# Causal additive attention: block widths cut to what the rows may see, loops written out

### What is the reference?

```python
def _L2_attn_ref(x, W1, b1, w2, b2):
    h = x.shape[-1]
    f = jnp.einsum('bih,ha->bia', x, W1[:h])
    g = jnp.einsum('bjh,ha->bja', x, W1[h:])
    t = jnp.tanh(f[:, :, None, :] + g[:, None, :, :] + b1)
    scores = jnp.einsum('bija,a->bij', t, w2[:, 0]) + b2[0]
    flag = jnp.tril(jnp.ones((n_seq, n_seq), dtype=x.dtype), -1)[None, :, :]
    e = jnp.exp(scores) * flag
    denom = jnp.sum(e, axis=-1, keepdims=True) + 1e-10
    w = e / denom
    return jnp.einsum('bij,bjh->bih', w, x)
...
t = _to_tokens(x)                     # (4, 4096, 128)
t = t + _L2_attn_ref(_ln_t(t), ...)
```

### What was edited?

Each engine's walk over the blocks was a hardware loop of four blocks, with waits on values worked out in registers; it is now written out for all 32 blocks, with waits on constants, and the semaphores of the attention are cleared after each image. A block of 128 rows is 128 x (block + 1) columns wide. Up to 2048 columns it is one pass, above that two, split near the middle at a multiple of 512. Each tanh ends at the last column that its own 8 rows need; the rest of a buffer holds what was there, so all eight buffers are set to zero by GpSimd once an image. The bias of the tanh is read from `f_bias` directly and not from a copy. The mask is an affine select on the last 128 columns instead of a multiply over 512. Exp, transposes, copies and products have the block's width.

```diff
@@ -1053,51 +1061,28 @@
 
 
 
-        JB = L // T
-        passes = [(J, off, min(PASS, J * T - off)) for J in range(1, JB + 1) for off in range(0, J * T, PASS)]
-        NP1 = [len([x for x in passes if x[0] == J]) for J in range(1, JB + 1)]
-        TOT_P = 4 * sum(NP1)
-        TOT_B = 4 * sum(J * 4 for J in range(1, JB + 1)) // 4
-
-        def walk(e, b, run):
-
-            np_, nb_ = 0, 0
-            for J in range(1, JB + 1):
-                mine = [x for x in passes if x[0] == J]
-                settled(e)
-                with e.Fori(0, 4) as r:
-                    p0 = b * TOT_P + (r * len(mine) + np_)
-                    b0 = b * TOT_B + (r * J + nb_)
-                    run(J, r, b * 32 + (r + 4 * (J - 1)), [(off, N, p0 + i, b0 + off // T) for i, (_, off, N) in enumerate(mine)])
-                np_ += 4 * len(mine)
-                nb_ += 4 * J
-
...
+        class Pass:
+            def __init__(s, blk, off, N, index, bank, last):
+                s.blk, s.row0, s.off, s.N, s.index, s.bank, s.last = blk, P * blk, off, N, index, bank, last
+                s.first = off == 0
+                s.banks = [(x, off // T + x, min(T, N - x * T)) for x in range(-(-N // T))]
+
+            def width(s, u, c):
+
+                return min(s.N, s.row0 + I8 * (4 * c + u) + I8 - s.off)
+
+        passes, banks = [], 0
+        for blk in range(L // P):
+            seen = P * (blk + 1)
+            half = seen if seen <= PASS else T * -(-seen // (2 * T))
+            for off in range(0, seen, half):
+                N = min(half, seen - off)
+                passes.append(Pass(blk, off, N, len(passes), banks, off + N == seen))
+                banks += len(passes[-1].banks)
+
+        def since(e, s, n):
+            if n > 0:
+                e.wait_ge(s, n)
 
         def val(i, per=1, n=0):
             return i * per + (CR + n + 1)
@@ -1124,54 +1109,50 @@
             e.wait_ge(f_red, of(b, NCH - 1, NCH))
             e.wait_ge(g_rdy, of(b, NCH - 1, NCH))
 
-            def block_(J, r, blk, mine, prev):
-                for i, (off, N, p, bank) in enumerate(mine):
-                    if i:
-                        prev = (J, blk, mine[i - 1])
-                    e.wait_ge(e_done, val(p) - 1)
-                    for u in range(4):
-                        e.wait_ge(th_done, val(p, 16, 4 * u + 3))
-                        for x in range(N // T):
-                            for c in range(4):
-                                m = e.matmul(ps[32 * c:32 * c + 32, x, :], w2pick[:, u, :],
-                                             tanh[(4 * u + c) % NT][:, x * T:x * T + T], start=(u == 0), stop=(u == 3))
-                        m.then_inc(sc_mm, 1)
-                        if prev and u == 1:
-                            attend(*prev)
-                        if prev and u == 2 and i == 0:
-                            turn_out(prev[1])
-
-            def attend(J, blk, last):
-
-                off, N, p, bank = last
-                e.wait_ge(m_done, val(p))
-                for x in range(N // T + 1):
-                    if x < N // T:
-                        e.wait_ge(t_sb, val(bank + x) - (2 if off + x else 1))
-                        for y in range(4):
-                            a = x * T + y * P
-                            m = e.transpose(ps[:, 4 + (off // T + x) % 2, y * P:y * P + P], scores[:, a:a + P], ident[:, :])
-                        m.then_inc(t_ps, 1)
-                    if x >= 1:
-                        z = off // T + x - 1
-                        e.wait_ge(t_sb, val(bank + x - 1))
+            def attend(a):
+
+                e.wait_ge(m_done, a.index + 1)
+                n = len(a.banks)
+                for i in range(n + 1):
+                    if i < n:
+                        x, z, m = a.banks[i]
+                        since(e, t_sb, a.bank + x - (1 if z else 0))
+                        for y in range(m // P):
+                            at = x * T + y * P
+                            t = e.transpose(ps[:, 4 + z % 2, y * P:y * P + P], scores[:, at:at + P], ident[:, :])
+                        t.then_inc(t_ps, 1)
+                    if i >= 1:
+                        x, z, m = a.banks[i - 1]
+                        e.wait_ge(t_sb, a.bank + x + 1)
                         if z == 0:
-                            e.wait_ge(att_s, val(blk) - 1)
-                        for y in range(4):
-                            m = e.matmul(ps[:, 6, 0:P + 1], scoresT[:, (z % 4) * T + y * P:(z % 4) * T + y * P + P],
-                                         tok[:, 4 * z + y, :], start=(z == 0 and y == 0), stop=(z == J - 1 and y == 3))
-                        m.then_inc(o_mm, 1)
+                            since(e, att_s, a.blk)
+                        for y in range(m // P):
+                            o = e.matmul(ps[:, 6, 0:P + 1], scoresT[:, (z % 4) * T + y * P:(z % 4) * T + y * P + P],
+                                         tok[:, 4 * z + y, :], start=(z == 0 and y == 0), stop=(4 * z + y == a.blk))
+                        o.then_inc(o_mm, 1)
 
             def turn_out(blk):
 
-                e.wait_ge(att_s, val(blk))
+                e.wait_ge(att_s, blk + 1)
                 e.transpose(ps[:, 7, 0:P], att, ident[:, :]).then_inc(at_ps, 1)
 
-            def finish(prev):
-                attend(*prev)
-                turn_out(prev[1])
-
-            walk_ahead(e, b, block_, finish)
+            prev = None
+            for a in passes:
+                since(e, e_done, a.index)
+                for u in range(4):
+                    e.wait_ge(th_done, 16 * a.index + 4 * u + 4)
+                    for x, z, n in a.banks:
+                        for c in range(4):
+                            m = e.matmul(ps[32 * c:32 * c + 32, x, 0:n], w2pick[:, u, :],
+                                         tanh[(4 * u + c) % NT][:, x * T:x * T + n], start=(u == 0), stop=(u == 3))
+                    m.then_inc(sc_mm, 1)
+                    if prev and u == 1:
+                        attend(prev)
+                    if prev and prev.last and u == 2:
+                        turn_out(prev.blk)
+                prev = a
+            attend(prev)
+            turn_out(prev.blk)
 
         def act_attn(e, b):
             ln_act(e, b, cols(a_xn))
@@ -1187,30 +1168,25 @@
             e.wait_ge(g_rdy, of(b, NCH - 1, NCH))
             e.wait_ge(f_red, of(b, NCH - 1, NCH))
 
-            def block_(J, r, blk, mine, prev):
-                if prev:
-                    e.wait_ge(th_done, val(prev[2][2], 16, 15))
-                e.activation(row_bias[:, :], f_bias[:, ds(r * A16 + (J - 1) * 64, A16)], ACT.Copy).then_inc(rb_done, 1)
-                e.wait_ge(rb_done, val(blk))
-                for i, (off, N, p, bank) in enumerate(mine):
-                    if i:
-                        prev = (J, blk, mine[i - 1])
-                    for u in range(4):
-                        e.wait_ge(sc_mm, val(p, 4, u) - 2)
-                        for c in range(4):
-                            e.activation(tanh[(4 * u + c) % NT][:, 0:N], a_g[:, off:off + N], ACT.Tanh,
-                                         bias=row_bias[:, 4 * c + u:4 * c + u + 1]).then_inc(th_done, 1)
-                        if prev and u == 0:
-                            exp(prev)
-
-            def exp(prev):
-                off, N, p, bank = prev[2]
-                e.wait_ge(sc_mm, val(p, 4, 3))
-                e.wait_ge(t_ps, val(bank) - 1)
-                e.activation(scores[:, 0:N], ps[:, 0:N // T, :].rearrange("p a t -> p (a t)"), ACT.Exp,
+            def exp(a):
+                e.wait_ge(sc_mm, 4 * a.index + 4)
+                since(e, t_ps, a.bank)
+                e.activation(scores[:, 0:a.N], ps[:, 0:4, :].rearrange("p a t -> p (a t)")[:, 0:a.N], ACT.Exp,
                              bias=b2c[:, :]).then_inc(e_done, 1)
 
-            walk_ahead(e, b, block_, exp)
+            prev = None
+            e.wait_ge(cleared, 2)
+            for a in passes:
+                for u in range(4):
+                    since(e, sc_mm, 4 * a.index + u - 1)
+                    for c in range(4):
+                        n, f = a.width(u, c), A16 * a.blk + 4 * c + u
+                        e.activation(tanh[(4 * u + c) % NT][:, 0:n], a_g[:, a.off:a.off + n], ACT.Tanh,
+                                     bias=f_bias[:, f:f + 1]).then_inc(th_done, 1)
+                    if prev and u == 0:
+                        exp(prev)
+                prev = a
+            exp(prev)
 
         def dve_attn(e, b):
             ln_dve(e, b, cols(xT), cols(a_xn))
@@ -1226,38 +1202,39 @@
                 e.reduce_sum(f_bias[:, c * (T // I8):(c + 1) * (T // I8)], sel[:, c % 2, :].rearrange("p (a s) -> p a s", s=I8),
                              axis=mybir.AxisListType.X).then_inc(f_red, 1)
 
-            def block_(J, r, blk, mine):
-                for i, (off, N, p, bank) in enumerate(mine):
```

(72 more changed lines are left out.)

### What did one profiled run look like?

The page is one execution under the profiler, slowest core; times in us unless marked ns, Lnnn a source line. Parts: engine busy times, 40 slices in busy tenths (PEclk is TensorE's granted clock), DMA queues, the critical chain, the costliest instruction groups (busy, mean ns, idle before and its releaser), DMA issues. The chain is left out here.

```text
span 20130.4 us, 708368 instructions
## 1 busy us (share of the span) xinstructions
PE 16154.8 (80%) x314884; PEld 8223.1 (41%) x314884; DVE 12469.6 (62%) x15168; ACT 14277.2 (71%) x22263; POOL 11187.4 (56%) x5731
## 2 busy tenths in 40 slices
PE   8888888667888888766888888766788888866666
PEld 4554443223554444223454444322455444422232
DVE  8997886104997888201898788510599788810132
ACT  5666776996665777898666677799666577789732
POOL 6995895002995889000898689400499589800000
PEclk9999999888999999888999999888899999988877
DMA  1111221000111222000111122100111122200023
GB/s 52 58 57 42 62 69 39 0 0 27 60 58 40 63 66 67 2 0 9 54 59 48 54 62 67 29 0 0 38 58 58 39 65 67 57 0 0 22 88 113
DMA packets 491538, 881.29 MB, mean 44 GB/s; under 512 B 106272, under 2 KB 107944, under 8 KB 485040
## 3 DMA queue, kind: packets, MB, share of 16 engines
q1 hardware_dynamic: 488624, 837.99, 13.8%
HBM read 639.47 MB, written 30.41 MB: 33 GB/s over the span
## 5 line engine op out<-in xcount | busy, mean ns | idle before, releaser
L680 POOL TENSOR_TENSOR arena<-arena 128x1024 f32<-128x1024 f32 x4096 | 9578.2, 2370 | 816.9 <-DVE arena L578 364.6
L578 DVE TENSOR_TENSOR_SCAN arena<-arena,ps 128x512 f32<-128x512 f32 x7168 | 8730.4, 1265 | 1067.8 <-issue 431.6
L501 ACT ACTIVATE arena<-arena,na 128x512 f32<-128x512 f32 x8192 | 5673.8, 719 | 2356.2 <-DVE arena L578 2304.0
L367 PEld LDWEIGHTS ps<-arena 64*64 64x64 f32 x262144 | 4509.4, 142 | 4075.1 <-DVE arena L578 2121.3
L391 PE MATMUL ps<-arena,pair 128*64 128x512 f32 x16384 | 4916.5, 664 | 1054.8 <-DVE ypad L607 632.5
L367 PE MATMUL ps<-arena 64*64 64x64 f32 x262144 | 5081.3, 229 | 363.7 <-DVE arena L578 285.4
L1201 ACT ACTIVATE arena<-V,row_bias 128x2048 f32<-128x2048 f32 (+3 forms) x3072 | 4535.6, 1564 | 135.1 <-PE ps L1136 124.6
L1136 PE MATMUL ps<-arena,w2pick 128*32 128x512 f32 x18432 | 2578.0, 702 | 1501.9 <-ACT arena L1210 937.7
L1256 POOL TENSOR_TENSOR arena<-arena,before 128x512 f32<-128x512 f32 x128 | 148.3, 1159 | 5436.2 <-ACT arena L1210 5436.2
L1235 DVE COPY arena<-ps 128x512 f32<-128x512 f32 x576 | 384.3, 688 | 4075.9 <-PE ps L1153 4075.4
L1136 PEld LDWEIGHTS ps<-arena,w2pick 128*32 128x32 f32 x18432 | 602.6, 124 | 3213.6 <-issue 2145.3
(11 more groups left out here) (210 smaller groups left out, 10751.1 us busy)
## 6 DMA issues: line engine op xcount, KB each, us to landing
arena<-c_rows_dram SPq DMA_DIRECT2D x4096, 128.0 KB
arena<-arena SPq DMA_DIRECT2D x640, 256.0 KB
arena<-in_u_dram SPq DMA_DIRECT2D x64, 1024.0 KB, 7.4
xT<-residual_dram SPq DMA_DIRECT2D x12, 2048.0 KB, 7.8
residual_dram<-xT SPq DMA_DIRECT2D x8, 2048.0 KB, 6.3
xT<-in_xT_dram SPq DMA_DIRECT2D x4, 2048.0 KB, 8.2
out_dram<-xT SPq DMA_DIRECT2D x4, 2048.0 KB, 6.3
c_rows_dram<-arena SPq DMA_DIRECT2D x320, 16.0 KB, 1.5
```

The costliest lines, as they stand in the source:

```text
L367: m = e.matmul(b[HP * x:HP * x + HP, u, at:at + HP], duT[HP * r:HP * r + HP, it % 2, j, g * HP:g * HP + HP], D[HP * r:HP * r + HP, 2 * q + ...
L501: e.activation(decay[:, j % NA, :], turned(d) if st.turn_b else d, ACT.Exp, scale=w["na"][:, st.kw, g, q:q + 1]).then_inc(a_ready, 1)
L578: e.tensor_tensor_scan(H[:, 2 * (i % NHS) + h, :], decay[:, j % NA, :], b_pair(i)[:, h, :], first, ALU.mult, ALU.add).then_inc(scan_done, 1)
L680: e.tensor_tensor(G[:, 2 * (i % NGS):2 * (i % NGS) + 2, :], H[:, 2 * (i % NHS):2 * (i % NHS) + 2, :], c.to_broadcast([P, 2, T]), ALU.mult) ...
```

### How long did it take before?

| what | value |
|---|---|
| time, median of 2 runs | 20122.81 us (20120.46 to 20125.17) |
| the profiled execution: time / span | 20132.21 / 20130.4 us |
| instructions | 708368 |
| TensorE busy | 16154.8 us (80%) |
| ScalarE busy | 14277.2 us (71%) |
| VectorE busy | 12469.6 us (62%) |
| GpSimd busy | 11187.4 us (56%) |
| tanh of the attention (L1201), 3072 | 4535.6 us |
| score matmuls (L1136), 18432 | 2578.0 us |

### What happened to the run time?

Change in run time: -3.1%.

| | before | after |
|---|---|---|
| time, median of 2 runs | 20122.81 us | 19500.47 us (19497.24 to 19503.7) |
| span of the profiled execution | 20130.4 us | 19495.5 us |
| instructions | 708368 | 701313 |

The ratio is 0.9693, 95% interval 0.9665 to 0.9721: faster by 3.1%.

A forecast was written before the change was run, and what follows sets the result against it. The prediction took ScalarE, nearly all tanh, to bound layer 2's attention. From 20,123 us it took 492 us of ScalarE work and 60 us of waits, added 20 us for slower VectorE work: 19,591 us, range 19,500 to 19,690 us.

The forecast's parts named there:

- The price of a column: ScalarE in layer 2's attention: 0.834 ns a column over a fixed 282 ns; 129,024 fewer tanh columns, 107.6 us an image.
- The count of instructions: Tanh on ScalarE in the attention: stays 768 an image, since both versions make 48 passes.
- The row-bias copies: ScalarE in the attention: 32 copies of 0.216 us and their small waits go, 10 us an image.
- The waits for TensorE: ScalarE's 53 us of waiting in the first image's attention: net 15 us gained an image, 60 us for four.
- the even split: Blocks of two passes: halves of nearly equal width remove most waits where 512 columns follow 2048, 30 us an image.
- the charge for the first blocks: Blocks 128 to 512 wide, now 5 to 10 us each, expose exp, mask, transpose, product: 15 us an image lost.
- The clearing: GpSimd zeroing 16,384 columns: 38 us an image, hidden beside layer norm and projections; slower VectorE work may cost 5 us.
- its way to end within 2%: Clearing stands wholly before the first tanh (4 x 38 us), no gain in waits: about 19,780 us; within 2%, chance 0.12.
- The sum: All terms together for the attention: 133 us gained an image, from 20,123 us down to 19,591 us.

### Why the prediction held, and which of its terms were mis-sized

**The main cause** is ScalarE's columns in the attention. From the first tanh to the last exp, tanh and exp were busy 113.7 us less in the first image (108.8 + 4.9), which is 455 of the 622 us gained when taken four times. ScalarE's shorter waits for TensorE are the second part, 109 us over the four images. With the old widths put back and everything else of the change kept, the kernel took 20078.5 us, only 52 us below the 20130.7 us of before on that chip. With the blocks widened in steps of 128 columns, but every tanh as wide as its pass and long blocks still split after 2048 columns, it took 19752.3 us, 326 us less, and with each tanh cut to what its rows need as well 19651.3 us, another 101 us less. The split near the middle brings it to the measured 0.9693 of before. Its share is 141 us by the ratios and 152 us by the traces, where ScalarE's waits for TensorE fell by 36 to 39 us an image.

**The price of a column: right.** The prediction worked out 0.834 ns a column and 282 ns for each tanh from the shapes 512 and 2048, and 129,024 tanh columns fewer an image, 107.6 us; the trace has 108.8 us. It put exp at 5 us and it was 4.9 us. With only the tanh widened again to its pass, 30,720 columns an image brought 25.3 us of tanh and, on the mean of the four images, 25.3 us of time. The Trainium skill, "ScalarE: Activation LUTs", section "What ACT_TABLE_LOAD costs", puts an activation with a pointer bias at about 280 ns + 0.833 ns for each column; this trace agrees, with 1996 ns at 2048 columns and 1569 ns at 1536.

**The count of instructions: right.** Both versions have 768 tanh an image, so no fixed cost was added or removed.

**The row-bias copies: near.** These are the small copies of the bias that the tanh no longer needs. Predicted 10 us an image with their small waits; 6.7 us of copies and 6.1 us of small gaps went, 13 us. With the old widths put back and the rest of the change kept, the attention of the first image was 15.4 us shorter than before, 13.4 us on the mean of the four.

**The waits for TensorE: the term that was mis-sized.** The prediction put the waits at 53 us, took 30 us off for the even split and charged 15 us for the first blocks, net 15 us. They fell by 29.1 us, from 56.8 to 27.7 us. The larger error is the charge for the first blocks. The prediction had the shorter first blocks expose the chain behind them (exp, mask, transpose, product); but in blocks 0 to 15 ScalarE waited 4.1 us where it had waited 6.3 us. The chain shrinks with the block. What TensorE does for block 0 in the middle of block 1, and the wait of ScalarE behind it, before and then after:

```profile
3486.81 1.12 PE L1153 MATMUL ps<-ident,arena 128*128 128x128 f32 x4
...
3490.95 1.93 PE L1136 MATMUL ps<-arena,w2pick 128*32 128x512 f32 x8
...
3492.95 2.56 ACT L1201 ACTIVATE arena<-V,row_bias 128x512 f32<-128x512 f32 x4 [2.80 <-PE ps L1136]
```

```profile
3462.55 0.48 PE L1122 MATMUL ps<-ident,arena 128*128 128x128 f32 x1
...
3464.14 1.08 PE L1146 MATMUL ps<-arena,w2pick 128*32 128x256 f32 x8
...
3465.29 1.89 ACT L1184 ACTIVATE arena<-V,arena 128x264 f32<-128x264 f32 x4 [0.96 <-PE ps L1146]
```

From the first transpose to the next score product it was 4.1 us with four transposes and now is 1.6 us with one, at a granted clock (the clock TensorE was allowed, where 1.00 is 2.4 GHz) of 0.50, which is 1.2 GHz, both times.

The 30 us for the even split came out near by two errors that nearly cancel. From block 16 on the waits fell from 50.5 to 23.7 us, 26.8 us. But with the split after 2048 kept and the rest of the change made they are 61.2 us there: the narrower blocks and tanh add 10.7 us, which the prediction did not see, and the even split takes 37.5 us off. Nor did most of the waits of before lie at 512 columns after 2048: those (blocks 16 to 19) made 28.6 us of 56.8 us, about half, and the 1024-column passes after 2048 (blocks 20 to 23) 16.9 us. The mechanism of these waits was as predicted. Before, in block 16 (timeline rows of the kernel before):

```profile
3860.08 7.45 ACT L1201 ACTIVATE arena<-V,row_bias 128x512 f32<-128x512 f32 x12
...
3864.54 1.51 PEld L1153 LDWEIGHTS ps<-ident,arena 128*128 128x128 f32 x8 [1.66 <-issue]
...
3869.29 2.19 PE L1161 MATMUL ps<-ypad,arena 128*128 128x129 f32 x16
...
3871.42 1.92 PE L1136 MATMUL ps<-arena,w2pick 128*32 128x512 f32 x16
...
3872.55 7.68 ACT L1201 ACTIVATE arena<-V,row_bias 128x2048 f32<-128x2048 f32 x4 [4.67 <-PE ps L1136]
```

ScalarE issued twelve tanh of 512 columns in 7.45 us, and then stood for 4.67 us, while TensorE did transposes and products from 3864.5 to 3871.4 us before it read the next group. After, in the same block, where 640 columns follow 1536:

```profile
3770.93 8.16 ACT L1184 ACTIVATE arena<-V,arena 128x528 f32<-128x528 f32 x12
...
3774.95 0.86 PEld L1122 LDWEIGHTS ps<-ident,arena 128*128 128x128 f32 x8 [0.20 <-issue]
...
3777.82 2.11 PE L1130 MATMUL ps<-ypad,arena 128*128 128x129 f32 x16
...
3779.86 0.16 PEld L1146 LDWEIGHTS ps<-arena,w2pick 128*32 128x32 f32 x8
...
3781.22 5.97 ACT L1184 ACTIVATE arena<-V,arena 128x1536 f32<-128x1536 f32 x4 [2.13 <-PE ps L1146]
```

The transposes and products now take 4.9 us (3774.95 to 3779.86), since 1536 columns need 12 of each and not 16, the twelve tanh beside them last 8.16 us, and 2.13 us of waiting are left. Some of the 6.9 us of before is the clock: the granted clock was 0.64 in the first 2 us of that stretch and 1.00 after it, and 1.00 all through the later stretch. With the split after 2048 kept, the same 16 transposes and 16 products took 6.2 us at a granted clock of 1.00, so about 0.7 us of the 2.0 us is the clock and 1.3 us the shorter pass.

**The clearing: hidden, and free.** The prediction charged 5 us an image for slower VectorE work beside it, and its way to end within 2% was the clearing standing in front of the first tanh. GpSimd's timeline after, and ScalarE's start:

```profile
3409.34 10.34 POOL L1225 MEMSET arena<- 128x12288 f32 x1 [80.28 <-SPq L241]
3435.99 3.51 POOL L1228 MEMSET arena<- 128x4096 f32 x1 [16.32 <-DVE V L1057]
```

```profile
3453.22 1.28 ACT L1167 ACT_TABLE_LOAD   x1
3454.51 1.71 ACT L1184 ACTIVATE arena<-V,arena 128x8 f32<-128x8 f32 x7
```

The clearing took 10.34 + 3.51 us in each of the four images, not the 38 us worked out from a multiply, and ended at 3439.5 us, 15 us before the first tanh. VectorE beside it was no slower. Two of its groups in the layer norm, before and then after:

```profile
L1049 DVE TENSOR_TENSOR V<-V,arena 128x512 f32<-128x512 f32 x8 | 5.5, 692 | 14.7 <-ACT arena L1039 14.7
...
L1045 DVE TENSOR_TENSOR V<-xT,ps 128x512 f32<-128x512 f32 x8 | 5.5, 682 | 1.5 <-PE ps L1011 1.5
```

```profile
L1057 DVE TENSOR_TENSOR V<-V,arena 128x512 f32<-128x512 f32 x8 | 5.5, 692 | 14.7 <-ACT arena L1047 14.7
...
L1053 DVE TENSOR_TENSOR V<-xT,ps 128x512 f32<-128x512 f32 x8 | 5.5, 682 | 1.5 <-PE ps L1019 1.5
```

**The sum.** Predicted 133 us an image, measured 156.3 us in the first and 154.5 us on the mean of the four. The difference of 23 us in the first is the waits (14 us), the clearing (5 us), the copies with their small gaps (3 us) and the columns (1 us). All of these were errors to the same side, so the time, 19500.5 us, lies only 0.5 us inside the lower edge of the range of 19,500 to 19,690 us, 90 us from the 19,590 us named. The two runs, 19497.24 and 19503.7 us, lie on either side of that edge: that the median lies inside is luck. Another 17 us between the two profiled spans lie outside the stretches from first tanh to last exp, where the prediction had nothing, and 14 us of them ahead of the first tanh. It started at 3468.9 us before, at 3454.5 us in the changed kernel and between 3456.9 and 3471.3 us in the four kernels with parts of the change undone, whose stages ahead of it are the same. Why is open.

### What carries over to other kernels?

When one engine is busy for some 95% of a stage, as ScalarE here (1205.5 of 1268.6 us), count its columns and its instructions before and after, price both from two shapes of its rows, and most of the change is known; here the removed columns came back in full. Then ask of each narrower stretch what another engine does during it: work that comes once a pass and depends on the pass before needs a pass long enough to cover it, so cutting only the short pass turned part of the gain into waits here, and an even split gave it back. Ask too whether that work shrinks with the stretch: in the first blocks it did, and the waits did not grow. Price a memset by a memset and not by a multiply.

### What did the runs show of the hardware?

GpSimd wrote zeros at 0.84 to 0.86 ns a column (12,288 columns in 10.34 us, 4,096 in 3.51 us), where its multiply of two float32 tensors took 2.32 ns a column (2371 ns for 1024). A select over 128 columns took 292 ns. While it wrote 12,288 columns, VectorE's six float32 additions and multiplications over 512 columns took 0.68 to 0.69 us each, as they did before without it. The narrowest tanh, over 8 columns, took 293 ns, close to the 282 + 8 x 0.834 = 289 ns of the line through 512 and 2048.
